# Sixteen short pixel copies for four long ones, and the second image's load behind the gates, in a two-block vision tower

## The edit

Each of GpSimd's four copies a pair (4 pixel columns of 112 partitions, 784 elements in a partition) becomes four copies of one column (196 elements), made one after the other in the step of the old one; the semaphore `px_done` counts sixteen for a pair, and the waits on it are scaled. And in the loop over pairs 1 to 27, SyncE issues the load of the second image (`img` 1) after the write and the reads of the gates, where it stood ahead of them; the first image's load stays ahead.

```diff
         LN_AT = (-8, -7, -5)
-        PX_AT = (-31, -30, -28, -27)
+        PX_WIDE, PX_AT = 1, (-31, -31, -31, -31, -30, -30, -30, -30, -28, -28, -28, -28, -27, -27, -27, -27)
+        PX_EACH = HP // (2 * PX_WIDE)
...
-            def load_images(n):
+            def load_images(n, imgs=(0, 1)):
 
-                for img in range(2):
+                for img in imgs:
                     if not first_pairs(n, 1):
-                        sp.wait_ge(px_done, 4 * n - 1 + img)
+                        sp.wait_ge(px_done, 4 * PX_EACH * n - (1 - img) * PX_EACH)
                         alone(sp)
                     load_image(n, img)
...
             with sp.Fori(1, NPAIR - 4) as t:
-                load_images(t + 4)
+                load_images(t + 4, (0,))
                 spread_gates(t)
+                load_images(t + 4, (1,))
...
-            def by_pixel(n, side, img):
+            def by_pixel(n, piece):
 
-                if side == 0:
-                    pool.wait_ge(x_in[img], 16 * 2 * CH * (n + 1))
-                if not first_pairs(n, 1):
-                    pool.wait_ge(emb_done, 2 * n - 1 + side)
-                alone(pool)
-                q = slice(side * HP // 2, side * HP // 2 + HP // 2)
+                side, img, at = piece // (2 * PX_EACH), piece // PX_EACH % 2, piece % PX_EACH
+                if at == 0:
+                    if side == 0:
+                        pool.wait_ge(x_in[img], 16 * 2 * CH * (n + 1))
+                    if not first_pairs(n, 1):
+                        pool.wait_ge(emb_done, 2 * n - 1 + side)
+                    alone(pool)
+                q = slice(side * HP // 2 + PX_WIDE * at, side * HP // 2 + PX_WIDE * at + PX_WIDE)
                 pool.tensor_copy(xpx[img][:, q], xin[img][0:64 + KR].rearrange("p a (b q) -> p q (a b)", q=PATCH)[:, q]).then_inc(px_done, 1)
...
-                    for i in range(4):
-                        if x := due(r, parity, k, PX_AT[i], PX_AT[i]):
-                            by_pixel(x[0], i // 2, i % 2)
+                    for piece in range(4 * PX_EACH):
+                        if x := due(r, parity, k, PX_AT[piece], PX_AT[piece]):
+                            by_pixel(x[0], piece)
...
                 if part % (HP // 2) == 0:
-                    pe.wait_ge(px_done, 4 * n + 2 + 2 * (part // (HP // 2)))
+                    pe.wait_ge(px_done, 4 * PX_EACH * n + 2 * PX_EACH + 2 * PX_EACH * (part // (HP // 2)))
```

More of the change, by code:

```diff
@@ L518, in rstd @@
                 pool.tensor_tensor(sth[:, 1, :], st[:], sth[:, 0, :], ALU.subtract).then_inc(done, 1)
-            def by_pixel(n, side, img):
-                if side == 0:
-                    pool.wait_ge(x_in[img], 16 * 2 * CH * (n + 1))
-                if not first_pairs(n, 1):
-                    pool.wait_ge(emb_done, 2 * n - 1 + side)
-                alone(pool)
-                q = slice(side * HP // 2, side * HP // 2 + HP // 2)
+            def by_pixel(n, piece):
[7 more added lines that the diff above has]
+                q = slice(side * HP // 2 + PX_WIDE * at, side * HP // 2 + PX_WIDE * at + PX_WIDE)
                 pool.tensor_copy(xpx[img][:, q], xin[img][0:64 + KR].rearrange("p a (b q) -> p q (a b)", q=PATCH)[:, q]).then_inc(px_done, 1)
-            for side in range(2):
-                for img in range(2):
-                    by_pixel(0, side, img)
+            for piece in range(4 * PX_EACH):
+                by_pixel(0, piece)
             def rstd_a(n):
```

## The program it belongs to

```python
x: (64, 3, 224, 224)
patches = x.reshape(B, C, nH, p, nW, p).transpose(0, 2, 4, 1, 3, 5).reshape(B, nH * nW, C * p * p)
h = jnp.einsum('bnk,ek->bne', patches, W) + b              # 196 tokens of 64 for each image
h = h + L0_attn(layernorm(h))                              # 8 heads
topk_vals, topk_idx = jax.lax.top_k(gate_logits, TOP_K)    # L0_ffn: 8 experts, all of them computed
combine = (one_hot(topk_idx, 8) * softmax(topk_vals)[..., None]).sum(axis=1)
hid = relu(einsum('td,edh->teh', x_flat, W1) + b1)
out = einsum('ted,te->td', einsum('teh,ehd->ted', hid, W2) + b2, combine)
h = h + L1_attn(layernorm(h))
h = h + L1_ffn(layernorm(h))                               # 64 experts, top 2, sorted through DRAM
```

## Baseline

| | |
|---|---|
| median of 3 runs | 2338.7 us (2330.36 to 2339.47) |
| profiled execution | 2343.11 us, its span 2341.3 us |
| busy over the span: PE, VectorE, ScalarE, GpSimd | 79%, 70%, 64%, 48% |
| busy from 300 to 1700 us: PE, VectorE, ScalarE, GpSimd | 1213.2, 1147.8, 1115.7, 673.7 of 1400 us |
| granted TensorE clock, 300 to 1700 us | 0.94 |
| one round (write of the gates to write of the gates) | 1043.6 to 1098.3 us |
| bytes of one image's load | 3 x 196 KB and 3 x 189 KB |
| issues of both images' loads in that round | 1026.82 to 1033.24 us |
| DMA engines over 90% busy, at 119 to 138 GB/s | 1028 to 1047 us |
| GpSimd's four copies `xpx<-xin` in that round | start at 1012.55, 1014.59, 1025.06, 1028.30 us |

### One profiled run, no edit

One profiled execution on the slowest core, in us unless ns is written; L12 is line 12 of the kernel. 1 busy time (PEld: TensorE's weight loads), 2 busy tenths in 40 slices (PEclk: granted clock), 3 DMA queues, 4 the chain that ended last, 5 costly groups with the idle time before them and its releaser, 6 DMA issues.

```text
span 2341.3 us, 57032 instructions
## 1 busy us (share of the span) xinstructions
PE 1851.1 (79%) x15478; PEld 1343.3 (57%) x15478; DVE 1630.8 (70%) x5038; ACT 1494.6 (64%) x6061; POOL 1123.0 (48%) x1611
## 2 busy tenths in 40 slices
PE   2678888888888888888888888888888735887780
PEld 2345556666665655555565666666666425776670
DVE  1366887888888878778787877888888533444443
ACT  0588787888887877777787877778888311222220
POOL 2323444455554444444444444444544334777771
PEclk9799998999999999999999989999998857879895
DMA  7844444455555544455444444444410137545446
GB/s 101 96 69 70 73 73 73 73 81 84 86 78 75 78 74 73 76 82 90 74 73 73 73 73 73 73 73 73 74 33 35 61 27 118 128 125 128 123 105 165
DMA packets 240081, 192.33 MB, mean 82 GB/s; under 512 B 89151, under 2 KB 220368, under 8 KB 239840
## 3 DMA queue, kind: packets, MB, share of 16 engines
q1 hardware_dynamic: 180576, 149.24, 40.7%
q10 hardware_dynamic: 42624, 27.05, 4.9%
q0 software_dynamic: 16640, 13.13, 2.5%
HBM read 170.41 MB, written 21.08 MB: 82 GB/s over the span
## 4 chain that ended last, share of the span: by engine, by line
PE 29%; DVE 23%; DMA 15%; ACT 15%; issue 11%; ACTq 3%; SPq 3%; POOL 1%; DVEq 0%; POOLq 0%
DMA gate_scratch<-combT 5%; DMA gates_b<-gate_scratch 5%; ACT e L989 5%; DVE p L1224 4%; DVE nmax L1206 3%; ACT p L999 3%; PE ps_o L724 3%; PE ps_b L911 3%; DVE us L1202 2%; DVE hid L1297 2%; ACTq L1112 2%; ACT us L940 2%; DVE xh_c L1261 2%; DMA y_scratch<-yo,dst 2%; PE ps_t L710 2%
## 5 line engine op out<-in xcount | busy, mean ns | idle before, releaser
L496 POOL TENSOR_SCALAR_AFFINE_SELECT e<-e 98x196 f32<-98x196 f32 x512 | 198.9, 389 | 686.3 <-ACT e L989 682.7
L989 ACT ACTIVATE e<-ps_s,nmax 98x196 f32<-98x196 f32 x1024 | 438.4, 452 | 91.2 <-DVE nmax L1206 90.9
L999 ACT ACTIVATE p<-e,rins 98x98 f32<-98x98 f32 (+1 forms) x1024 | 436.1, 454 | 1.6 <-POOL e L496 1.6
L1206 DVE TENSOR_REDUCE nmax<-ps_s 98x2 f32<-98x392 f32 x512 | 287.1, 561 | 167.2 <-PE ps_s L701 163.9
L504 POOL DMA_INDIRECT rows_scratch<-rows,posi x256 | 257.0, 1004 | 107.2 <-issue 101.1
L940 ACT ACTIVATE pt<-ps_t 98x294 f32<-98x294 f32 x512 | 229.5, 448 | 122.2 <-PE ps_t L710 117.4
L1224 DVE TENSOR_TENSOR p<-p,rins 98x294 f32<-98x294 f32 x512 | 302.9, 592 | 5.7
L582 POOL DMA_INDIRECT y_scratch<-yo,dst x264 | 256.6, 972 | 103.1 <-issue 66.5
L700 PE MATMUL ps_s<-xh_a,us 128*98 128x196 f16 x1024 | 232.0, 264 | 67.5 <-DVE us L1202 67.3
L1105 ACT ACTIVATE hT<-ps_b 128x128 f32<-128x128 f32 x264 | 73.1, 277 | 298.1 <-PE ps_b L911 204.7
L710 PE MATMUL ps_t<-ident,p 98*98 98x98 f32 x1536 | 244.3, 271 | 6.4 <-ACT pt L940 3.3
(11 more groups left out here) (254 smaller groups left out, 4793.1 us busy)
## 6 DMA issues: line engine op xcount, KB each, us to landing
gates_b<-gate_scratch SPq DMA_DIRECT2D x128, 392.0 KB, 5.4
xin<-in_x SPq DMA_DIRECT2D x192, 196.0 KB
xin<-in_x SPq DMA_DIRECT2D x192, 189.0 KB
wt<-in_E1W ACTq DMA_DIRECT2D x264, 96.0 KB
xr<-rows_scratch SPq DMA_DIRECT2D x264, 33.0 KB
raw<-y_scratch SPq DMA_DIRECT2D x32, 196.0 KB
y_scratch<-yo,dst POOLq DMA_INDIRECT x264
rows_scratch<-rows,posi POOLq DMA_INDIRECT x256
```

The lines of the kernel that those rows point to most:

```text
L989: last = act.activation(e1[k % NA][:, b, :], ps_s[k % 2][0:LB, L * b:L * b + L], ACT.Exp, bias=nmax[k % NA][:, b:b + 1], accum_out=sums[k ...
L999: last = act.activation(p2[k % NA][:, LB * b:LB * b + LB * (b + 1)], e1[k % NA][:, b, 0:LB * (b + 1)], ACT.Exp, scale=rins[k % NA][:, 0, b ...
L1206: dve.tensor_reduce(nmax[k % NA][:], ps_s[k % 2][0:LB, 0:2 * L].rearrange("p (b m) -> p b m", b=2), AX, ALU.max, negate=True).then_inc(max ...
```

## Measured

New time over old: 0.9543, so faster.

| | before | after |
|---|---|---|
| median, us | 2334.62 (4 runs) | 2228.43 (2225.93 to 2229.88, 4 runs) |
| ratio to the kernel before | | 0.9543, 95% interval 0.9517 to 0.957 |
| span of the profiled execution, us | 2341.3 | 2227.1 |
| mean round (writes of the gates 1 to 27), us | 55.81 | 51.60 |
| granted TensorE clock, whole span | 0.895 | 0.887 |

The kernel is 106 us faster, outside the forecast range on the fast side. The rounds hold all of it: 26 x (55.81 - 51.60) = 109 us. (The profiled execution before took 2343.11 us, above the median, so its rounds show slightly more.) The granted clock of TensorE was a little lower over the span and about the same in the stretch of the rounds, 0.93 before and 0.94 after from 300 to 1600 us.

What follows compares the result with a forecast made beforehand. In the 27 image-loading rounds PE, VectorE and ScalarE hand work to each other, VectorE close to full. 62 + 37 = 99 us, cut to three quarters, 74 us, gave 2265 us, 8 times in 10 within 2235 to 2310 us.

Steps and rivals of the forecast that it cites:

- the sum: In the 27 rounds that load images: 62 us from the gates' wait plus 37 us from the pixel copies, together 99 us.
- the discount: Of the 99 us expected, three quarters were taken, 74 us, since the other engines wait in turn.
- The gates' term: VectorE's wait for the gates, 2.3 us in each of 27 rounds, goes when one image's load moves behind: 62 us.
- Why the write was late: Gates' write queued behind both loads, reads 5.99 us later; one load moved, it finds free engines, gates some 4.5 us earlier.
- The copies' term: Sixteen short pixel copies on GpSimd let VectorE in between: perhaps 1.2 us a round, 31 x 1.2 = 37 us.
- How copies stall VectorE: VectorE's product of p stands still until GpSimd's copy ends: 1.81 us beside a 1.52 us copy, 0.465 in the median.
- The feared opposite: Second image's load, about 18 us later, lands late and GpSimd stalls ahead of the masks; 1 us a round: 2366 us.

## Afterwards

### Why the sum came close and the discount was wrong

**The main cause.** The change freed each round from a chain of transfers. Before it, the end of a GpSimd copy released the loads of two images, the small write of the gates could not finish until those loads had drained, and VectorE waited for the gates. With both whole loads ahead of the write, the time from the first load to the reads of the gates was 22.3 us in the mean. Moving the second load behind the gates cut the time from the write to the reads from 5.35 to 1.61 us in the mean of 27 rounds, and VectorE's wait for the gates from 55.5 to 0.7 us in 1300 us of the trace; alone it brought 66 us (ratio 0.9718, 0.9676 to 0.9761). The short copies, once the loads no longer set the pace, brought 36 us more, by letting VectorE in between: the longest product of `p` beside a copy fell from 1826 to 844 ns. The two make 102 us of the 106 us measured (2334.62 to 2228.43 us, ratio 0.9543).

**The gates' term was right.** The forecast took VectorE's wait for the gates, 2.3 us a round in 27 rounds, as 62 us. With the load moved alone the kernel took 2264.44 us, 66 us less by the ratio, and none of VectorE's other waits grew.

**Why the write was late was right in one half.** The forecast said that the write stood behind the loads on the queue, and that it would find free engines without them. Issued on ScalarE's queue past the loads, it took as long (5.26 us to the reads, against 5.35, in the mean of 27 rounds), and the kernel 2333.79 against 2333.76 us: it is the engines and not the queue. With the second load cut to one of its 14 patch rows, still ahead of the write, it took 1.6 us. The Trainium skill, in DMA: Bandwidth & Descriptors, section "Issuing engines are not separate DMA queues", says that transfers of all issuing engines run on the same 16 DMA engines and interleave. The trace agrees as far as the engines go; here interleaving did not let the write of 12.2 KB through any sooner from the other queue. The forecast's gain of 4.5 us came from one of the longer rounds; the mean is 3.7 us.

**The copies' term was right in size, but holds on a condition that the forecast didn't see.** It said 37 us for short copies. They measured 36 us with a lightened second load in both kernels (2262.67 against 2226.62 us), and 16 us with both whole loads ahead of the gates (2317.59 us, ratio 0.9933). There VectorE was busy for 54.9 us less, but its wait for the gates grew from 55.5 to 71.1 us in 1300 us: in the mean round the write was ready 0.85 us sooner after the first load, and the reads still went out 22.5 us after it, against 22.3. Besides, the forecast put twelve more instructions on GpSimd at nothing, as it is idle for half of the time. But the load is issued when the third copy ends, and from that copy's start to the load it is 2.36 us with four short copies, where it was 1.76 with a long one: 0.6 us a round as long as the loads set the pace. The forecast added the two terms as if each stood alone; alone they make 82 us, together 106. And that 37 met 36 is in part luck: the 1.2 us a round behind it was put down with a "perhaps", while VectorE's busy time fell by 52.8 us, 1.7 us for each of 31 rounds.

**How copies stall VectorE was right.** The instructions that grew beside a copy in every round have their operands in the on-chip buffer that both engines use. The product of `p`, 0.465 us in the median, took 1.81 us beside a long copy that had begun 0.03 us before it, and 0.83 us beside short ones. The cast of `xh_c`, which the forecast left out, took up to 1.405 us, and 0.564 us at most with short copies. With three quarters of the copying left out the longest product was 0.637 us. In the same rounds reductions that read the accumulator banks kept their 0.56 us. The Trainium skill, in SBUF — State Buffer, section "SBUF: two separate sides", says that VectorE and GpSimd share a port pair as an exclusive lock, which the first to start holds for its whole instruction, and that this concerns VectorE's instructions with two inputs in that buffer or in a two-port mode. The traces agree for the product, which has two inputs there: it waits to the end of a copy, but not of the four. The cast has one input, and no run here shows in which mode it ran.

**The step that failed is the discount.** The forecast summed 62 + 37 = 99 us and then took three quarters, 74 us, "since the other engines wait in turn". Nothing in the rows asked for it. Of a 106 us gain the sum missed 7 us and the discounted figure 32. The runs showed no such loss. VectorE's waits for TensorE's scores were 4.6 us a round before and after (107.1 of 1300 us and 116.9 of 1300 us, in rounds of 55.81 and 51.60 us), and TensorE and ScalarE had room for the same work in the shorter round: their busy time a round was 48.3 and 44.4 us before, 47.2 and 43.8 us after. What interplay there was between the parts went the other way, and made the two worth more together than apart.

**The feared opposite didn't come.** The second image's load now starts 19.5 us behind the first one's (1031.29 against 1011.82 us), where it started 3.9 us behind it, so some 16 us later and not 18, and the copies never waited for it from 300 to 1600 us. GpSimd's waits for pixels in the whole span are 48.5 us in five waits, against 51.0 us in five before.

**What stays open.** The two parts bring 24 us beyond the sum of the parts. That the loads ahead of the write are behind this is shown by the lightened loads, with which short copies were worth 36 us instead of 16; that leaves a few us, within the intervals, unexplained. How the loss of the short copies divides between the stretch from the first load to the reads, which stayed at 22.3 to 22.5 us, and the 0.6 us of the longer third copy is read from the rounds of the traces and not from a run of its own. What the clock gave is not told apart either: from 300 to 1600 us it was 0.93 before, 0.96 with the load moved alone, and 0.94 with both changes.

### What to carry to other kernels

Ask of a small late transfer what big ones are in flight when it is issued, and move those behind it, or make them shorter; another issuing queue may do nothing. Where a transfer started by one engine sets the pace of a round, an engine's saved time counts only outside the stretch from that start to the landing, and the length of the operation that releases the transfer counts in full, on an engine that is idle for half of the time too. So two changes can be worth more together than apart, and each should be tried with the other in place. A sum of measured waits and stalls needs a measured reason before it is cut.

### What the runs showed of the hardware that was not expected

- A copy of 196 elements in a partition on GpSimd takes 517 ns in the median, against 1524 ns for one of 784: four short ones take 2.13 us where one long one takes 1.52, about 0.15 us more for each.
- A write of 12.2 KB issued while the loads drained took 5.35 us in the mean until the reads behind it went out on SyncE's queue, and 5.26 us on ScalarE's; with the second load moved or cut to one patch row it took 1.6 us.
- A simple instruction of VectorE with one input and one output also grew beside the copies: the cast of `xh_c`, 0.366 us in the median before, took 1.38 to 1.41 us once a round in 27 rounds, beside the second copy, and at most 0.564 us with short copies.
